# Seven layer norms of a fused transformer block: the epsilon moves from an addition behind the aggregate into the statistics tile

## The chip, the cores and the metric

The kernel runs on one core of one Trainium2 chip. The metric is device microseconds (us) of one execution; lower is better. One execution was also taken with the hardware profiler, and its trace is what the rows below come from.

## What is computed

Six residual sublayers on x of 4 sequences of 32 tokens, 128 wide, so 128 rows of 128 numbers, one row to a partition. The first and fourth also attend to a context of 4 x 512 rows. Each sublayer reads a layer norm of x without gain or bias:

```python
def _layernorm(x, axis=-1, eps=1e-05):
    m = jnp.mean(x, axis=axis, keepdims=True)
    v = jnp.var(x, axis=axis, keepdims=True)
    return (x - m) / jnp.sqrt(v + eps)
...
x = x + _L0_xattn_ref(_layernorm(x, axis=-1), ctx_1024, ...)
x = x + _L0_attn_ref(_layernorm(x, axis=-1), ...)
x = x + _L0_ffn_ref(_layernorm(x, axis=-1), ...)
x = x + _L1_xattn_ref(_layernorm(x, axis=-1), ctx_1024, ctx_1024, ...)
x = x + _L1_attn_ref(_layernorm(x, axis=-1), ...)
x = x + _L1_ffn_ref(_layernorm(x, axis=-1), ...)
```

Inside the second sublayer (differential attention) stands a seventh norm, of the attention's output, with gain and bias. The third sublayer (a mixture of 8 experts, the best 2 per token, computed densely) puts an RMS norm with weight `ln_w` on top of its layer norm, with the float32 machine epsilon under its root. The sixth is a mixture of 8 experts with one chosen, beside a shared one.

## The kernel before

Everything is float32 and one tile of 128 partitions; there is no loop over the data, the sublayers follow each other. The instructions of each engine are written out by hand in one block per engine, and named semaphores (`s["..."]`) order them between engines; a semaphore `v_step` orders VectorE's own dependent instructions. No scheduler moves anything.

- SyncE (L276 to L296) issues all input transfers at the start, then waits for the last result and stores it.
- TensorE transposes each normed tile (`turn_y`, L853 to L856), multiplies, and in between runs two kinds of work that nothing in the chain waits for at that moment: `fill` (L858), matmuls of a zero tile `blank`, and `bg` (L865), pieces of the fourth sublayer's key and value projection.
- ScalarE does the exponentials, gates and some copies out of PSUM.
- VectorE does the rest, the norms among it.
- GpSimd (POOL) sets some constants at the start and then computes the power -0.5 for each norm (`rsqrt`, L309 to L311), one exponential-like power (L318), and masks for the fourth sublayer.

A norm is `layernorm(k, n, src)` (L342 to L354). VectorE: `bn_stats` writes for each row six numbers into `st6[:, n, :]`: count, mean and sum of squared deviations of one half of the elements, then the same of the other half. `bn_aggr` makes mean and variance `mv[:, n, :]` out of them. A `tensor_scalar` on one number per row writes variance + EPS to `ve[:, k]`, which raises `var`. GpSimd waits for `var`, computes `rs = ve ** -0.5`, raises `rstd`. VectorE then computes `yN = (src - mean) * rs`, TensorE transposes it, VectorE copies the transposed tile to `yT`, and the sublayer's first matmuls start.

The norms by k: 0 (first sublayer, of `x0`), 1 (second), 2 (inside the second, written out at L498 to L508, where `tz` is computed while GpSimd works and the result is the new `xs[2]`), 3 (third, L512 to L522, where `tensor_scalar` L517 multiplies and adds, to fold both roots into one), 4, 5, 6 (the later sublayers). In 5 and 6 a function `meanwhile` puts one more VectorE instruction between the variance and the wait for `rs`. In the profile's rows tile names have lost their numbers: `st` is `st6`, `x` any `xs`.

Of the kernel before, what the change touches and what calls it, by code (L numbers as in the profile page):

```python
# [20 lines left out]
ALU = mybir.AluOpType  # L21
# [3 lines left out]
P = 128  # L25
B, L, D = 4, 32, 128
# [11 lines left out]
EPS = 1e-5  # L38
RMS_EPS = float(np.finfo(np.float32).eps)
# [46 lines left out]
def build(nc, A, out):  # L86
    with ExitStack() as ctx:
        def sb(name, shape, dt=F32):
            return ctx.enter_context(nc.sbuf_tensor(name, shape, dt))
# [6 lines left out]
        s = Sems()  # L96
# [26 lines left out]
        def cv(i):  # L123
            return col[:, i:i + 1]
# [10 lines left out]
        half = sb("half", [P, 1])  # L135
        blank = sb("blank", [P, P])
        euler = sb("euler", [P, 1])
        warm = sb("warm", [P, 1])
        st6 = sb("st6", [P, 6, 6])
        mv = sb("mv", [P, 6, 2])  # L140
        ve = sb("ve", [P, 8])
        rs = sb("rs", [P, 8])
        yN = sb("yN", [P, D])
        yT = sb("yT", [P, D])
        xs = [x0] + [sb(f"x{i}", [P, D]) for i in range(1, 7)]
# [74 lines left out]
        PS = ctx.enter_context(nc.psum_tensor("PS", [P, 8, 512], F32))  # L220
# [45 lines left out]
        def over_heads(engine, dst, inv):  # L266

            return engine.tensor_tensor(dst.rearrange("p (j h d) -> p j h d", j=NJ, h=HL),
                                        inv.unsqueeze(2).unsqueeze(3).broadcast_to([P, NJ, HL, DH]),
                                        mask_q.unsqueeze(1).unsqueeze(3).broadcast_to([P, NJ, HL, DH]), ALU.mult)  # L270
# [4 lines left out]
        @block.sync  # L275
        def _(sp):  # L276
            sp.dma_start(x0[:], A["x"]).then_inc(s["x_in"], 16)
            sp.dma_start(con[:], A["con"]).then_inc(s["con_in"], 16)
            sp.dma_start(w0[:, 0:2], A["w0"][:, 0:2]).then_inc(s["w0_in"], 16)
            sp.dma_start(col[:], A["col"]).then_inc(s["col_in"], 16)  # L280
            sp.dma_start(ctxT[:], A["ctxT"]).then_inc(s["ctxT_in"], 16)
            sp.dma_start(w0[:, 2:8], A["w0"][:, 2:8]).then_inc(s["w0_rest_in"], 16)
            sp.dma_start(ctxN[:], A["ctxN"]).then_inc(s["ctxN_in"], 16)
            sp.dma_start(w2[:], A["w2"]).then_inc(s["w2_in"], 16)
            sp.dma_start(w1[:], A["w1"]).then_inc(s["w1_in"], 16)
            sp.dma_start(row[:], A["row"].partition_broadcast(P)).then_inc(s["row_in"], 16)
            sp.dma_start(wr[:], A["wr"]).then_inc(s["wr_in"], 16)
            sp.dma_start(b2[:], A["b2"]).then_inc(s["b2_in"], 16)
            for e in range(0, E0N, 2):
                sp.dma_start(wab[:, e:e + 2], A["wab"][:, e:e + 2]).then_inc(s[f"wab{e}_in"], 16)  # L290
                sp.dma_start(wdn[:, e:e + 2], A["wdn"][:, e:e + 2]).then_inc(s[f"wdn{e}_in"], 16)
            sp.dma_start(wgu[:], A["wgu"]).then_inc(s["wgu_in"], 16)
            sp.dma_start(wdo[:], A["wdo"]).then_inc(s["wdo_in"], 16)
            sp.wait_ge(s["x"], 3)
            sp.dma_start(out, xs[6][:]).then_inc(s["out_done"], 16)
            sp.wait_ge(s["out_done"], 16)  # L296


        @block.gpsimd
        def _(g):  # L300
            g.memset(blank[:], 0.0).then_inc(s["blank"], 1)  # L301
            g.memset(half[:], -0.5).then_inc(s["half"], 1)
            g.memset(euler[:], float(np.e))
            for tile in (kb, vb):
                last = g.memset(tile[:], 0.0)
            last.then_inc(s["zeros"], 1)
            g.wait_ge(s["half"], 1)

            def rsqrt(k):  # L309
                g.wait_ge(s["var"], k + 1)  # L310
                g.tensor_tensor(rs[:, k:k + 1], ve[:, k:k + 1], half[:], ALU.pow).then_inc(s["rstd"], 1)  # L311

            rsqrt(0)
            rsqrt(1)
            rsqrt(2)
            rsqrt(3)
            g.wait_ge(s["tw_d"], 1)
            g.tensor_tensor(tw[:, 1:2], euler[:], tw[:, 0:1], ALU.pow).then_inc(s["tw_e"], 1)  # L318
            rsqrt(4)
            g.wait_ge(s["qxT"], 1)  # L320
            for b in range(1, B):
                g.tensor_tensor(qbx[:, b], qxT[:, b * L:(b + 1) * L].unsqueeze(1).broadcast_to([P, HL, L]),
                                mask_h.unsqueeze(2).broadcast_to([P, HL, L]), ALU.mult).then_inc(s["qbx"], 1)
            for b in range(B - 1):
                g.wait_ge(s["rx"], b + 1)
                if b >= 2:
                    g.wait_ge(s["ux_mm"], b - 1)
                over_heads(g, rmx[:, b % 2], rx[:, b]).then_inc(s["rmx"], 1)
            rsqrt(5)
            rsqrt(6)  # L330
# [3 lines left out]
        def _(v):  # L334
            steps = [0]

            def step():

                steps[0] += 1
                return steps[0]  # L340

            def layernorm(k, n, src, meanwhile=None):  # L342

                v.bn_stats(st6[:, n, :], src).then_inc(s["v_step"], 1)  # L344
                v.wait_ge(s["v_step"], step())
                v.bn_aggr(mv[:, n, :], st6[:, n, :]).then_inc(s["v_step"], 1)
                v.wait_ge(s["v_step"], step())
                v.tensor_scalar(ve[:, k:k + 1], mv[:, n, 1:2], EPS, None, ALU.add).then_inc(s["var"], 1)  # L348
                if meanwhile:
                    meanwhile()  # L350
                v.wait_ge(s["rstd"], k + 1)
                if n:
                    v.wait_ge(s["yN_turned"], n)
                v.tensor_scalar(yN[:], src, mv[:, n, 0:1], rs[:, k:k + 1], ALU.subtract, ALU.mult).then_inc(s["yN"], 1)  # L354


            v.wait_ge(s["x_in"], 16)
            layernorm(0, 0, xs[0][:])
            v.wait_ge(s["yN_turned"], 1)
            v.tensor_copy(yT[:], PS[:, 7, 0:P]).then_inc(s["yT"], 1)  # L360
# [61 lines left out]

            v.wait_ge(s["x"], 1)
            layernorm(1, 1, xs[1][:])
            v.wait_ge(s["yN_turned"], 2)
            v.tensor_copy(yT[:], PS[:, 7, 0:P]).then_inc(s["yT"], 1)
# [40 lines left out]
            for k in range(4):  # L467
                n, h = divmod(k, 2)
# [18 lines left out]
            for k in range(4):  # L487
                n, h = divmod(k, 2)
# [6 lines left out]

            v.wait_ge(s["a1_mm"], 1)
            a1 = PS[:, 2, 0:D]
            v.bn_stats(st6[:, 5, :], a1).then_inc(s["v_step"], 1)  # L498
            v.wait_ge(s["v_step"], step())
            v.bn_aggr(mv[:, 5, :], st6[:, 5, :]).then_inc(s["v_step"], 1)  # L500
            v.wait_ge(s["v_step"], step())
            v.tensor_scalar(ve[:, 2:3], mv[:, 5, 1:2], EPS, None, ALU.add).then_inc(s["var"], 1)
            v.wait_ge(s["gl"], 1)
            v.scalar_tensor_tensor(tz[:], a1, mv[:, 5, 0:1], gl[:], ALU.subtract, ALU.mult).then_inc(s["v_step"], 1)
            v.wait_ge(s["v_step"], step())
# [3 lines left out]


            v.wait_ge(s["x"], 2)
            v.bn_stats(st6[:, 2, :], xs[2][:]).then_inc(s["v_step"], 1)  # L512
            v.wait_ge(s["v_step"], step())
            v.bn_aggr(mv[:, 2, :], st6[:, 2, :]).then_inc(s["v_step"], 1)
            v.wait_ge(s["v_step"], step())

            v.tensor_scalar(ve[:, 3:4], mv[:, 2, 1:2], 1.0 + RMS_EPS, RMS_EPS * EPS, ALU.mult, ALU.add).then_inc(s["var"], 1)  # L517
            v.wait_ge(s["rstd"], 4)
            v.wait_ge(s["yN_turned"], 2)
            v.tensor_scalar(yN[:], xs[2][:], mv[:, 2, 0:1], rs[:, 3:4], ALU.subtract, ALU.mult).then_inc(s["yN"], 1)  # L520
            v.wait_ge(s["yN_turned"], 3)
            v.tensor_scalar(yT[:], PS[:, 7, 0:P], cv(C_LNW), None, ALU.mult).then_inc(s["yT"], 1)  # L522

            def route(n, bias):

# [63 lines left out]

            v.wait_ge(s["acc"], E0N + 1)  # L590
            layernorm(4, 3, xs[3][:])
            v.wait_ge(s["yN_turned"], 4)
            v.tensor_copy(yT[:], PS[:, 7, 0:P]).then_inc(s["yT"], 1)
# [686 lines left out]
```

## Time and profile before

| | us |
|---|---|
| median of 3 runs | 118.29 |
| lowest, highest | 117.87, 120.16 |
| the profiled execution | 118.63 |
| its span, first to last instruction | 116.5 |

The profiled execution lies 0.34 us above the median, and 2.13 us of it lie outside the span. PE is TensorE's matmuls, PEld its weight loads, DVE is VectorE, ACT ScalarE, POOL GpSimd. A number like L348 is a line of the kernel before.

### The profile page before, as it was taken

How to read it: one execution, taken by the hardware profiler on the slowest of the kernel's cores; microseconds unless marked ns; L12 is line 12 of the kernel's file. 1: busy time of each engine (PE TensorE's matmuls, PEld its weight loads, DVE VectorE, ACT ScalarE, POOL GpSimd, SP SyncE). 2: the span in 40 equal slices, each digit the busy share in tenths (PEclk: the TensorE clock that was granted, in tenths of full speed). 3: DMA queues.
4: the chain of work that ended last, by engine and by line, in shares of the span. 5: the costliest groups of instructions: out<-in, count | busy, mean ns of one | idle time of the engine just before them, and what ended most of it. 6: DMA issues, size and time to landing. Idle time of an engine off the chain costs nothing.

```text
span 116.5 us, 2583 instructions
## 1 busy us (share of the span) xinstructions
PE 102.4 (88%) x975; PEld 87.6 (75%) x975; DVE 68.6 (59%) x227; ACT 51.5 (44%) x137; POOL 8.5 (7%) x23
## 2 busy tenths in 40 slices
PE   6978979778996999999998895989967979999991
PEld 6965869677685999999995543656946758799991
DVE  0323485387862495744664849598975394454552
ACT  5002504678742334334682579595800763032220
POOL 6100000100011010000011210101001000100000
DMA  2899999999999000000000000000000000000000
GB/s 74 255 383 409 289 409 423 423 418 413 451 395 383 41 6 3 0 0 0 6 0 3 0 0 0 6 0 0 6 0 0 0 0 6 0 0 0 0 8 23
DMA packets 3197, 14.08 MB, mean 121 GB/s; under 512 B 617, under 2 KB 1137, under 8 KB 2161
## 3 DMA queue, kind: packets, MB, share of 16 engines
q1 hardware_dynamic: 3184, 13.91, 30.6%
q8 instruction: 8, 0.13, 0.4%
q14 instruction: 5, 0.03, 0.1%
HBM read 13.84 MB, written 0.07 MB: 119 GB/s over the span
## 4 chain that ended last, share of the span: by engine, by line
PE 57%; DVE 16%; issue 12%; DMA 6%; ACT 3%; POOL 2%; SPq 1%; POOLq 1%; DVEq 0%; ACTq 0%
PE PS L851 49%; DMA ctxT<-in_ctxT 6%; PE PS L1103 5%; DVE nmx L601 5%; POOL rs L311 2%; PE PS L856 1%; DVE yN L354 1%; ACT kb L739 1%; ACT vb L739 1%; DVE st L344 1%; PE PS L988 1%; ACT ex L773 1%; ACT xe L805 1%; DVE um L459 1%; DVE ctxT L611 1%
## 5 line engine op out<-in xcount | busy, mean ns | idle before, releaser
L851 PE MATMUL PS<-blank 128*128 128x128 f32 x106 | 18.3, 309 | 1.0 <-POOL blank L301 1.0
L851 PEld LDWEIGHTS PS<-blank 128*128 128x128 f32 x106 | 16.2, 223 | 2.1 <-POOL blank L301 1.0
L851 PE MATMUL PS<-yT,wab 128*128 128x128 f32 x128 | 15.8, 276 | 0.2 <-DVE yT L522 0.2
L798 ACT ACTIVATE sa<-PS,col 128x128 f32<-128x128 f32 x32 | 9.2, 367 | 13.7 <-PE PS L851 13.7
L851 PEld LDWEIGHTS PS<-yT,wab 128*128 128x128 f32 x128 | 14.9, 192 | 0.4 <-DVE yT L522 0.4
L805 ACT ACTIVATE xe<-PS,nmx 128x512 f32<-128x512 f32 x16 | 10.8, 686 | 6.7 <-DVE nmx L601 6.7
L545 DVE SCALAR_TENSOR_TENSOR hT<-PS,col,sa 128x128 f32<-128x128 f32 x32 | 9.1, 344 | 6.8 <-ACT sa L798 3.7
L1103 PE MATMUL PS<-con,xe 128*128 128x128 f32 x64 | 10.0, 284 | 2.2 <-ACT xe L805 1.4
L601 DVE TENSOR_REDUCE nmx<-PS 128x1 f32<-128x512 f32 x16 | 9.9, 684 | 3.3 <-PE PS L851 3.3
L1103 PEld LDWEIGHTS PS<-con,xe 128*128 128x128 f32 x64 | 6.8, 141 | 6.7 <-ACT xe L805 4.4
L851 PE MATMUL PS<-yT,wgu 128*128 128x128 f32 x72 | 9.5, 278 | 0.2 <-DVE yT L685 0.2
L851 PEld LDWEIGHTS PS<-yT,wgu 128*128 128x128 f32 x72 | 8.7, 192 | 0.4 <-DVE yT L685 0.4
L311 POOL TENSOR_TENSOR rs<-ve,half 128x1 f32<-128x1 f32 x7 | 3.8, 549 | 69.5 <-DVE ve L348 55.7
L845 ACT ACTIVATE sa<-PS 128x256 f32<-128x256 f32 x9 | 3.4, 383 | 12.3 <-PE PS L851 12.3
L851 PE MATMUL PS<-wdn,hT 128*128 128x128 f32 x64 | 8.4, 277 | 0.0
L851 PEld LDWEIGHTS PS<-wdn,hT 128*128 128x128 f32 x64 | 7.7, 192 | 0.1
L739 ACT ACTIVATE kb<-PS 32x128 f32<-32x128 f32 x12 | 3.2, 268 | 7.7 <-PE PS L851 7.6
L851 PE MATMUL PS<-wdo,hT 128*128 128x128 f32 x36 | 5.4, 278 | 0.0
L851 PE MATMUL PS<-ctxT,w 128*128 128x128 f32 x36 | 5.4, 291 | 0.0
L851 PEld LDWEIGHTS PS<-wdo,hT 128*128 128x128 f32 x36 | 4.7, 192 | 0.2 <-DVE hT L694 0.2
L851 PEld LDWEIGHTS PS<-ctxT,w 128*128 128x128 f32 x36 | 4.6, 192 | 0.2 <-issue 0.2
L851 PE MATMUL PS<-kx,wab 32*128 32x512 f32 x32 | 4.6, 639 | 0.1
(200 smaller groups left out, 157.6 us busy)
## 6 DMA issues: line engine op xcount, KB each, us to landing
wab<-in_wab SPq DMA_DIRECT2D x4, 1024.0 KB, 16.0
wgu<-in_wgu SPq DMA_DIRECT2D x1, 2304.0 KB, 24.9
wdn<-in_wdn SPq DMA_DIRECT2D x4, 512.0 KB, 16.2
wdo<-in_wdo SPq DMA_DIRECT2D x1, 1152.0 KB, 27.0
ctxT<-in_ctxT SPq DMA_DIRECT2D x1, 1024.0 KB, 6.4
ctxN<-in_ctxN SPq DMA_DIRECT2D x1, 1024.0 KB, 9.0
w<-in_w SPq DMA_DIRECT2D x1, 512.0 KB, 9.8
w<-in_w SPq DMA_DIRECT2D x1, 384.0 KB, 6.9
```

The lines of the kernel that those rows point to most:

```text
L311: g.tensor_tensor(rs[:, k:k + 1], ve[:, k:k + 1], half[:], ALU.pow).then_inc(s["rstd"], 1)
L344: v.bn_stats(st6[:, n, :], src).then_inc(s["v_step"], 1)
L354: v.tensor_scalar(yN[:], src, mv[:, n, 0:1], rs[:, k:k + 1], ALU.subtract, ALU.mult).then_inc(s["yN"], 1)
L459: return v.tensor_tensor(dst.rearrange("p b (g d) -> p b g d", d=DH), u[:, :, 0:D].rearrange("p b (g d) -> p b g d", d=DH), norm.rearrange ...
L545: v.scalar_tensor_tensor(hT[:, e % 2, f], PS[:, ab_banks(e, f)[1], f * P:(f + 1) * P], cv(C_B1B + n), sa[:, n % 4], ALU.add, ALU.mult).the ...
L601: v.tensor_reduce(nmx[:, n:n + 1], PS[:, n % NJ, :], AX, ALU.max, negate=True).then_inc(s["nmx"], 1)
L739: last = a.activation(dst[r, :, q], src[r], ACT.Copy)
L798: a.activation(sa[:, n % 4], PS[:, ab_banks(e, f)[0], f * P:(f + 1) * P], ACT.Silu, bias=cv(C_B1A + n)).then_inc(s["sa"], 1)
L805: a.activation(xe[:, n % 3], PS[:, n % NJ, :], ACT.Exp, bias=nmx[:, n:n + 1], accum_out=smx[:, n:n + 1]).then_inc(s["xe"], 1)
L845: a.activation(sa1[:, n % 3], PS[:, n % 4, 0:256].rearrange("p (f t) -> p f t", f=FC1), ACT.Silu).then_inc(s["sa1"], 1)
L851: return t.matmul(o, lhsT, rhs, start=start, stop=stop, skip_group_check=True)
L1103: last = t.transpose(PS[:, bank, c * P:(c + 1) * P], xe[:, n % 3, c * P:(c + 1) * P], ident)
```

## The change

The statistics tile gets three further numbers per norm. They form a third triple whose count and mean are zero and whose third number is 128 times the constant (for norm 3: 128 x RMS_EPS x EPS / (1 + RMS_EPS)), set by GpSimd at the start. `bn_stats` writes the first six as before, `bn_aggr` reads all nine, and its variance then holds the constant. The `tensor_scalar` that wrote `ve` is gone in all seven norms, the tile `ve` with it; `bn_aggr` raises `var` itself and GpSimd reads `mv[:, n, 1:2]`. The factor 1 + RMS_EPS of norm 3 moves as its power -0.5 into the second operation of the instruction that writes `yT`. VectorE waits for the new semaphore `eps` ahead of the first norm.

```diff
--- before.py
+++ after.py
@@ -136,9 +136,8 @@
         blank = sb("blank", [P, P])
         euler = sb("euler", [P, 1])
         warm = sb("warm", [P, 1])
-        st6 = sb("st6", [P, 6, 6])
+        st6 = sb("st6", [P, 6, 9])
         mv = sb("mv", [P, 6, 2])
-        ve = sb("ve", [P, 8])
         rs = sb("rs", [P, 8])
         yN = sb("yN", [P, D])
         yT = sb("yT", [P, D])
@@ -300,6 +299,10 @@
         def _(g):
             g.memset(blank[:], 0.0).then_inc(s["blank"], 1)
             g.memset(half[:], -0.5).then_inc(s["half"], 1)
+            g.memset(st6[:, :, 6:8], 0.0)
+            g.memset(st6[:, 0:2, 8:9], D * EPS)
+            g.memset(st6[:, 3:6, 8:9], D * EPS)
+            g.memset(st6[:, 2, 8:9], D * RMS_EPS * EPS / (1.0 + RMS_EPS)).then_inc(s["eps"], 1)
             g.memset(euler[:], float(np.e))
             for tile in (kb, vb):
                 last = g.memset(tile[:], 0.0)
@@ -307,8 +310,9 @@
             g.wait_ge(s["half"], 1)
 
             def rsqrt(k):
+                n = (0, 1, 5, 2, 3, 4, 5)[k]
                 g.wait_ge(s["var"], k + 1)
-                g.tensor_tensor(rs[:, k:k + 1], ve[:, k:k + 1], half[:], ALU.pow).then_inc(s["rstd"], 1)
+                g.tensor_tensor(rs[:, k:k + 1], mv[:, n, 1:2], half[:], ALU.pow).then_inc(s["rstd"], 1)
 
             rsqrt(0)
             rsqrt(1)
@@ -341,11 +345,9 @@
 
             def layernorm(k, n, src, meanwhile=None):
 
-                v.bn_stats(st6[:, n, :], src).then_inc(s["v_step"], 1)
+                v.bn_stats(st6[:, n, 0:6], src).then_inc(s["v_step"], 1)
                 v.wait_ge(s["v_step"], step())
-                v.bn_aggr(mv[:, n, :], st6[:, n, :]).then_inc(s["v_step"], 1)
-                v.wait_ge(s["v_step"], step())
-                v.tensor_scalar(ve[:, k:k + 1], mv[:, n, 1:2], EPS, None, ALU.add).then_inc(s["var"], 1)
+                v.bn_aggr(mv[:, n, :], st6[:, n, :]).then_inc(s["var"], 1)
                 if meanwhile:
                     meanwhile()
                 v.wait_ge(s["rstd"], k + 1)
@@ -354,6 +356,7 @@
                 v.tensor_scalar(yN[:], src, mv[:, n, 0:1], rs[:, k:k + 1], ALU.subtract, ALU.mult).then_inc(s["yN"], 1)
 
 
+            v.wait_ge(s["eps"], 1)
             v.wait_ge(s["x_in"], 16)
             layernorm(0, 0, xs[0][:])
             v.wait_ge(s["yN_turned"], 1)
@@ -495,11 +498,10 @@
 
             v.wait_ge(s["a1_mm"], 1)
             a1 = PS[:, 2, 0:D]
-            v.bn_stats(st6[:, 5, :], a1).then_inc(s["v_step"], 1)
-            v.wait_ge(s["v_step"], step())
-            v.bn_aggr(mv[:, 5, :], st6[:, 5, :]).then_inc(s["v_step"], 1)
-            v.wait_ge(s["v_step"], step())
-            v.tensor_scalar(ve[:, 2:3], mv[:, 5, 1:2], EPS, None, ALU.add).then_inc(s["var"], 1)
+            v.bn_stats(st6[:, 5, 0:6], a1).then_inc(s["v_step"], 1)
+            v.wait_ge(s["v_step"], step())
+            v.bn_aggr(mv[:, 5, :], st6[:, 5, :]).then_inc(s["var"], 1)
+            v.wait_ge(s["var"], 3)
             v.wait_ge(s["gl"], 1)
             v.scalar_tensor_tensor(tz[:], a1, mv[:, 5, 0:1], gl[:], ALU.subtract, ALU.mult).then_inc(s["v_step"], 1)
             v.wait_ge(s["v_step"], step())
@@ -509,17 +511,14 @@
 
 
             v.wait_ge(s["x"], 2)
-            v.bn_stats(st6[:, 2, :], xs[2][:]).then_inc(s["v_step"], 1)
-            v.wait_ge(s["v_step"], step())
-            v.bn_aggr(mv[:, 2, :], st6[:, 2, :]).then_inc(s["v_step"], 1)
-            v.wait_ge(s["v_step"], step())
-
-            v.tensor_scalar(ve[:, 3:4], mv[:, 2, 1:2], 1.0 + RMS_EPS, RMS_EPS * EPS, ALU.mult, ALU.add).then_inc(s["var"], 1)
+            v.bn_stats(st6[:, 2, 0:6], xs[2][:]).then_inc(s["v_step"], 1)
+            v.wait_ge(s["v_step"], step())
+            v.bn_aggr(mv[:, 2, :], st6[:, 2, :]).then_inc(s["var"], 1)
             v.wait_ge(s["rstd"], 4)
             v.wait_ge(s["yN_turned"], 2)
             v.tensor_scalar(yN[:], xs[2][:], mv[:, 2, 0:1], rs[:, 3:4], ALU.subtract, ALU.mult).then_inc(s["yN"], 1)
             v.wait_ge(s["yN_turned"], 3)
-            v.tensor_scalar(yT[:], PS[:, 7, 0:P], cv(C_LNW), None, ALU.mult).then_inc(s["yT"], 1)
+            v.tensor_scalar(yT[:], PS[:, 7, 0:P], cv(C_LNW), (1.0 + RMS_EPS) ** -0.5, ALU.mult, ALU.mult).then_inc(s["yT"], 1)
 
             def route(n, bias):
```

POOL at the start of the program, before; `st`, `kb`, `vb` are the statistics and two tiles of zeros, `half` the exponent:

```order
L301 MEMSET blank 128x128
L302 MEMSET half 128x1
L303 MEMSET euler 128x1
L305 MEMSET kb 128x1024
L305 MEMSET vb 128x528
L311 ISA
L311 TENSOR_TENSOR rs<-ve,half 128x1 [waits var,half]
```

and now:

```order
L300 MEMSET blank 128x128
L301 MEMSET half 128x1
L302 MEMSET st 128x6x2
L303 MEMSET st 128x2
L304 MEMSET st 128x3
L305 MEMSET st 128x1
L306 MEMSET euler 128x1
L308 MEMSET kb 128x1024
L308 MEMSET vb 128x528
L315 ISA
L315 TENSOR_TENSOR rs<-mv,half 128x1 [waits var,half]
```

Four small memsets stand behind `half` and ahead of `euler`; the powers read `mv`.

DVE at norms 2 and 3, before:

```order
L498 BN_STATS st<-PS 128x6 [waits a1_mm]
L500 BN_AGGR mv<-st 128x2 [waits v_step]
L502 TENSOR_SCALAR ve<-mv 128x1 [waits v_step]
L504 SCALAR_TENSOR_TENSOR tz<-PS,mv,gl 128x128 [waits gl]
L508 SCALAR_TENSOR_TENSOR x<-tz,rs,xb 128x128 [waits rstd,xb,v_step]
L512 BN_STATS st<-x 128x6 [waits x]
L514 BN_AGGR mv<-st 128x2 [waits v_step]
L517 TENSOR_SCALAR ve<-mv 128x1 [waits v_step]
L520 TENSOR_SCALAR yN<-x,mv,rs 128x128 [waits yN_turned,rstd]
L522 TENSOR_SCALAR yT<-PS,col 128x128 [waits yN_turned]
```

and now:

```order
L501 BN_STATS st<-PS 128x6 [waits a1_mm]
L503 BN_AGGR mv<-st 128x2 [waits v_step]
L506 SCALAR_TENSOR_TENSOR tz<-PS,mv,gl 128x128 [waits gl,var]
L510 SCALAR_TENSOR_TENSOR x<-tz,rs,xb 128x128 [waits rstd,xb,v_step]
L514 BN_STATS st<-x 128x6 [waits x]
L516 BN_AGGR mv<-st 128x2 [waits v_step]
L519 TENSOR_SCALAR yN<-x,mv,rs 128x128 [waits yN_turned,rstd]
L521 TENSOR_SCALAR yT<-PS,col 128x128 [waits yN_turned]
```

The two writes of `ve` are gone; `tz` now waits for `var`, which the aggregate raises. At the other five norms one instruction is gone in the same place. PE, ACT and SP keep their instructions and their order.

## Rows read from the trace of the kernel before

**Rows 1.** Cores: span and mean granted TensorE clock.
```profile
core 0: 116.5 us, clock 1.000
```

**Rows 2.** Chain that ended last: start us, us, what; norm 1, and one later piece.
```profile
19.91 0.19 DVE mv L346
...
20.13 0.17 DVE ve L348
20.30 0.07 issue
20.36 0.56 POOL rs L311
...
89.17 10.34 issue
```

**Rows 3.** Instructions on tile ve: duration ns min/median/max, first and last start us.
```profile
L311 POOL TENSOR_TENSOR rs<-ve,half x7: 547/547/553, 3.5 to 99.5; 128x1 f32<-128x1 f32 x7
L348 DVE TENSOR_SCALAR ve<-mv x5: 153/154/155, 3.2 to 99.3; 128x1 f32<-128x1 f32 x5
L502 DVE TENSOR_SCALAR ve<-mv x1: 154/154/154, 33.2 to 33.2; 128x1 f32<-128x1 f32 x1
```

**Rows 4.** Timeline, norms 2 and 6: start us, us, engine line [idle before <-releaser].
```profile
33.15 0.15 DVE L502 TENSOR_SCALAR ve<-mv 128x1 f32<-128x1 f32 x1
33.23 0.34 DVE L504 SCALAR_TENSOR_TENSOR tz<-PS,mv,gl 128x128 f32<-128x128 f32 x1
33.39 0.55 POOL L311 TENSOR_TENSOR rs<-ve,half 128x1 f32<-128x1 f32 x1 [12.47 <-DVE ve L502]
...
99.09 0.18 DVE L346 BATCH_NORM_AGGREGATE mv<-st 128x2 f32<-128x6 f32 x1
...
99.55 0.55 POOL L311 TENSOR_TENSOR rs<-ve,half 128x1 f32<-128x1 f32 x1 [10.37 <-DVE ve L348]
```

**Rows 5.** Groups of VectorE by form: xcount | busy us, mean ns | idle before us.
```profile
L611 DVE COPY ctxN<-PS 128x512 f32<-128x512 f32 x4 | 2.7, 680 | 0.0
...
L346 DVE BATCH_NORM_AGGREGATE mv<-st 128x2 f32<-128x6 f32 x5 | 0.9, 182 | 0.2
...
L569 DVE TENSOR_SCALAR oh<-con,idf,tw 128x8 f32<-128x8 f32 x1 | 0.3, 291 | 0.0
...
L366 DVE COPY qbk<-PS 128x1 f32<-128x1 f32 x1 | 0.1, 148 | 0.0
```

**Rows 6.** Timeline, TensorE ahead of the transposes of norms 1, 3, 4, 5 and 6.
```profile
21.35 0.33 PE L856 MATMUL PS<-con,yN 128*128 128x128 f32 x1 [0.35 <-DVE yN L354]
...
36.22 0.33 PE L856 MATMUL PS<-con,yN 128*128 128x128 f32 x1 [0.78 <-DVE yN L520]
...
61.82 0.33 PE L856 MATMUL PS<-con,yN 128*128 128x128 f32 x1 [0.40 <-DVE yN L354]
...
89.67 0.33 PE L856 MATMUL PS<-con,yN 128*128 128x128 f32 x1 [0.56 <-DVE yN L354]
...
98.45 1.87 PEld L851 LDWEIGHTS PS<-blank 128*128 128x128 f32 x16
98.56 1.95 PE L851 MATMUL PS<-blank 128*128 128x128 f32 x16
...
100.59 0.14 PEld L856 LDWEIGHTS PS<-con,yN 128*128 128x128 f32 x1 [0.27 <-DVE yN L354]
```

**Rows 7.** Timeline, the start of the program.
```profile
0.91 0.10 POOL L303 MEMSET euler<- 128x1 f32 x1
0.94 0.95 POOL L305 MEMSET kb<- 128x1024 f32 x1
...
2.67 0.29 DVE L344 BATCH_NORM_STATS2 st<-x 128x6 f32<-128x128 f32 x1 [2.67 <-DMA x<-in_x]
...
9.06 0.16 PEld L851 LDWEIGHTS PS<-ctxT,qpT 128*32 128x32 f32 x8 [1.24 <-DMA ctxT<-in_ctxT]
```

**Rows 8.** DMA, 40 equal slices of the span (2.91 us each), GB/s moved.
```profile
GB/s 74 255 383 409 289 409 423 423 418 413 451 395 383 41 6 3 0 0 0 6 0 3 0 0 0 6 0 0 6 0 0 0 0 6 0 0 0 0 8 23
```

## The prediction

> **What bounds the kernel now.** I read the cores' line first: one core, and the granted clock is 1.000 over the whole span, the upper of TensorE's two levels (2.4 GHz) [rows 1]. No stretch of the span owes its length to the lower one, and a change of 0.2 us in the waits gives no reason to expect it to.
>
> Next I read the chain of waits, because the change touches single instructions of 0.15 us, which no share of busy time would show. At norm 1 the chain runs through the aggregate `mv`, the addition `ve`, a gap, and the power on POOL [rows 2]. The reader should see that nothing else stands between 19.91 and 20.36: each instruction waits for the one before. The chain's view loses its thread once, a piece of 10.34 us called issue from 89.17 on [rows 2], so for norm 6 I took the timeline instead: aggregate at 99.09, power at 99.55 [rows 4], the same pattern. Norms 1 to 6 all stand in such a row of single steps, between the last product of one sublayer and the first of the next. Norm 0 does not: its results are ready before the context arrives (below).
>
> Then I asked whether the instruction behind the norm, the transpose on TensorE, is really waiting, or held by fills and background pieces ahead of it in its queue. In front of norms 1, 3, 4 and 5 TensorE is idle for 0.35, 0.78, 0.40 and 0.56 us, released by `yN` each time [rows 6]. In front of norm 6 the weight load is idle for 0.27 us [rows 6].
>
> Last, the transfers. They run at some 400 GB/s for 13 slices, to about 38 us, and hardly after [rows 8]. What could be set by absolute time and not by the chain is the start of the program, up to the context's arrival.
>
> **The change part by part.**
>
> *The addition leaves the chain, six times.* Before, from the start of the aggregate to the start of the power: 20.36 - 19.91 = 0.45 us [rows 2], and 99.55 - 99.09 = 0.46 us [rows 4]. It is made of the aggregate's 0.182 [rows 5], a gap of 20.13 - 19.91 - 0.182 = 0.038 us to the addition, the addition's 0.154 [rows 3], and 20.36 - 20.13 - 0.154 = 0.076 us until POOL starts. Now it is the aggregate, and POOL's gap behind it: 0.182 + 0.076 = 0.258 us. That takes 0.192 us off each norm: the addition and the gap ahead of it.
>
> *The aggregate reads nine numbers and not six.* The trace has no aggregate of nine. From below: it costs nothing more, if the aggregate's time is all fixed. A better number comes from the slope of VectorE: a copy of 512 columns takes 680 ns, one of 1 column 148 ns [rows 5], so 532 / 511 = 1.04 ns for each further column, and three more cost 3 ns. From above: the longest VectorE instruction with a handful of columns is `oh` at 291 ns [rows 5]; an aggregate as long would leave 0.45 - 0.291 - 0.076 = 0.08 us to gain. I take 3 ns, because the six-column aggregate at 182 ns is near the 148 ns of a one-column copy, so it has no large price per column. The bounds stay in the range. The gap to POOL is the other unknown, as POOL now waits for another kind of instruction. At best it is as short as the gap between two VectorE instructions, 0.038 and not 0.076: 0.038 us more per norm.
>
> Per norm 0.192 - 0.003 = 0.189 us, and for norms 1 to 6 it is 6 x 0.189 = 1.13 us. With the bounds: 6 x 0.08 = 0.5 us at the least and 6 x (0.192 + 0.038) = 1.4 us at the most.
>
> The Trainium skill, page "VectorE: DVE Perf Modes", section on the TRN2 errata, has a table that prices a VectorE instruction from SBUF at 58 cycles plus its columns, at 0.96 GHz. By that the addition is (58 + 1) / 0.96 = 61 ns, and six of them 0.37 us, a third of my sum. The addition's row shows 154 ns, and the chain pays a gap beside it, so the trace does not agree; the same section also reports a measured fixed term of about 150 cycles, and that one the row bears out.
>
> *Is the gain used behind the norm?* `yN` comes 0.19 us earlier, at norm 3 by 0.38 (norm 2 is inside the same sublayer and ends in the `x` that norm 3 reads). TensorE's idle times of 0.35, 0.78, 0.40, 0.56 and 0.27 us [rows 6] are each longer than 0.19, and the 0.78 longer than 0.38. Only norm 6 is close: weight loads of the fills end at 98.45 + 1.87 = 100.32, and the transpose would start at 100.59 - 0.19 = 100.40. But the last fill matmul's modelled end is 98.56 + 1.95 = 100.51 [rows 6]. If that end held the transpose, norm 6 would keep 0.08 and not 0.19. Matmuls overlap with the load behind them elsewhere, so I count it full.
>
> *Norm 2's `tz`.* It ran beside the addition, from 33.23 to 33.57, while POOL worked from 33.39 to 33.94 [rows 4]. It now waits for the aggregate through `var`, starts near 33.15, and ends before POOL does, near 33.75. POOL stays the last wait; the cost is nothing.
>
> *Norms 5 and 6, the instruction in between.* It runs while POOL works, and still does: 0.55 us of power [rows 4] over some 0.28. Nothing.
>
> *Norm 3's factor.* The multiply goes into the second slot of an instruction that is issued anyway. Nothing, or a few ns.
>
> *Four more memsets and a wait on `eps`.* They are small, and POOL starts such memsets 0.03 us apart (0.91 and 0.94 [rows 7]). So `eps` is raised near 1.1 us, while VectorE waits for the transfer of x until 2.67 [rows 7]. Queued behind the wait is all of VectorE's work; the cover is 1.5 us, and behind it TensorE waits 1.24 us more for the context [rows 7]. The two zero tiles end 0.1 us later, and the power of norm 0 stands behind them, at 3.5 [rows 3]. Cost nothing. By the same 1.24 us, norm 0's own 0.19 us gains nothing.
>
> *What is late next.* Behind each norm the same chain goes on: transpose, copy, products, all relative to `yN`. The transfers are over by about 38 us [rows 8], and no transfer is waited for behind the start, so none turns up as a new bound when norms 1 to 3 bring the third sublayer forward by 0.57 us.
>
> The sum against the profiled execution: 118.63 - 1.13 = 117.50 us, span 115.4. That execution is 0.34 above the median of the runs shown, so I forecast the median: 118.29 - 1.13 = 117.16, given as 117.2.
>
> **The rivals.**
>
> *A small instruction costs less than it lasts.* At norm 2, `tz` starts 33.23 - 33.15 = 0.08 us after the addition's start [rows 4], so VectorE overlaps the heads of two instructions. If the removed addition is worth only these 0.08 us, six give 0.5 us: 117.8. The same comes out if the nine-number aggregate lasts 291 ns. For it: the overlap is real. Against it: in the chain the addition waits for the aggregate's end and POOL for the addition's [rows 2], and `tz` waited for neither. The price of the Trainium skill's page would give 117.9 and belongs to this case.
>
> *The aggregate becomes slow (this ends slower).* Place: the same six steps. If three triples cost a second pass, the aggregate would last 0.22 + 0.182 = 0.40 us. It decides from 0.45 - 0.076 = 0.374 us of aggregate on; at 0.40 each norm loses 0.03 us, in all 0.17: 118.5. For it: an odd number of triples is a form that the trace does not show. Against: 182 ns for six numbers against 148 for a copy of one leaves 34 ns that could double.
>
> *TensorE's fills hold norm 6.* The fill's 8 matmuls end at 100.51 by the profile. Then 0.11 us of the sum is lost: 117.3.
>
> *The change does not do what it says.* A triple with count zero might be left out by the aggregate, and the constant would be missing. The time would be the forecast's, as the instructions stay.
>
> **How the numbers follow.** The forecast, with a count-zero triple honoured or not, 0.80; the fills at norm 6, 0.05; the cheap addition or the half-slow aggregate, 0.08; the slow aggregate, 0.04; more than 1.4 us off, 0.03. The three runs before spread from 117.87 to 120.16, so a median of a few runs may stray by some 0.4 us, more upward. The range reaches from 117.16 - 0.27 (all of the upper bound) - 0.4 = 116.5 up to 118.3, which takes in the 117.8 of the first rival with the same stray. A measurement of this kernel can tell about 2% from no change, which is 2.4 us. All cases lie within it; only stray leads out: faster 0.03, same 0.95, slower 0.02.
>
> **What would show it.** In the profile after: the aggregate at 182 to 190 ns reading 128x9, POOL starting 0.26 us after the aggregate's start, seven VectorE instructions fewer, TensorE's idle ahead of the transposes shorter by 0.19 (norm 3: 0.38, norm 6: down to 0.08), and a span of 115.4. The prediction is wrong in its main step if the aggregate lasts over 0.2 us or the gap to POOL grows; wrong in its cover if a transpose waits for fills; wrong in its frame if the time between two norms changes.

## The result and the profile after

| | before | changed |
|---|---|---|
| median us | 118.43 (4 runs, 117.87 to 120.16) | 117.06 (4 runs, 116.66 to 117.30) |
| the profiled execution | 118.63 | 117.30 |
| its span | 116.5 | 115.4 |

The ratio to before is 0.9895, with a 95% interval of 0.9853 to 0.9937: 0.6 to 1.5% faster, less than the 2% that the prediction took for what a measurement can tell. The forecast was 117.2. The medians hold every execution, while the ratios leave out those in a slower state, over 1.5% above the fastest of their kernel, here the 120.16 of before. Between the medians lie 1.37 us, where the prediction had 1.13.

The two profiled executions differ by 1.33 us, 1.1 of it in the span. Part of the spread between executions is in the landing of the last store, which came 1.5 to 1.6 us after the issue in nine of the twelve profiles here and 2.7 to 3.2 us after it in three; where it matters below, I compare a stretch that holds neither this store nor the arrival of the inputs.

The chain of waits of the changed kernel at norm 1 (start us, us, what), to be laid beside [rows 2]:

```profile
19.56 0.30 DVE st L348
19.86 0.02 issue
19.89 0.20 DVE mv L350
20.09 0.07 issue
20.16 0.56 POOL rs L315
20.72 0.03 issue
20.75 0.36 DVE yN L356
```

The addition and one gap are gone. From the aggregate's start to the power's it is now 20.16 - 19.89 = 0.27 us and not 0.45. The instructions on tile `mv` (duration ns min/median/max, first and last start us):

```profile
L315 POOL TENSOR_TENSOR rs<-mv,half x7: 547/547/553, 3.4 to 98.5; 128x1 f32<-128x1 f32 x7
L350 DVE BATCH_NORM_AGGREGATE mv<-st x5: 195/195/196, 3.0 to 98.2; 128x2 f32<-128x9 f32 x5
```

The aggregate reads nine numbers in 195 ns, where six took 182 [rows 5]. The power is what it was [rows 3]. Norms 2 and 6 in the timeline (start us, us, engine line), to be laid beside [rows 4]:

```profile
32.73 0.20 DVE L503 BATCH_NORM_AGGREGATE mv<-st 128x2 f32<-128x9 f32 x1
...
32.97 0.35 DVE L506 SCALAR_TENSOR_TENSOR tz<-PS,mv,gl 128x128 f32<-128x128 f32 x1
33.01 0.55 POOL L315 TENSOR_TENSOR rs<-mv,half 128x1 f32<-128x1 f32 x1 [12.30 <-DVE mv L503]
...
98.18 0.20 DVE L350 BATCH_NORM_AGGREGATE mv<-st 128x2 f32<-128x9 f32 x1
98.30 0.25 DVE L680 COPY x<-PS 128x128 f32<-128x128 f32 x1
98.46 0.55 POOL L315 TENSOR_TENSOR rs<-mv,half 128x1 f32<-128x1 f32 x1 [10.19 <-DVE mv L350]
```

`tz` ends at 33.32, before the power at 33.56, as forecast. TensorE ahead of the transposes, to be laid beside [rows 6]:

```profile
21.15 0.33 PE L855 MATMUL PS<-con,yN 128*128 128x128 f32 x1 [0.17 <-DVE yN L356]
...
35.66 0.33 PE L855 MATMUL PS<-con,yN 128*128 128x128 f32 x1 [0.43 <-DVE yN L519]
...
61.09 0.33 PE L855 MATMUL PS<-con,yN 128*128 128x128 f32 x1 [0.23 <-DVE yN L356]
...
88.77 0.33 PE L855 MATMUL PS<-con,yN 128*128 128x128 f32 x1 [0.38 <-DVE yN L356]
...
97.54 1.87 PEld L850 LDWEIGHTS PS<-blank 128*128 128x128 f32 x16
97.65 1.95 PE L850 MATMUL PS<-blank 128*128 128x128 f32 x16
...
99.50 0.14 PEld L855 LDWEIGHTS PS<-con,yN 128*128 128x128 f32 x1
```

The four waits of norms 1, 3, 4 and 5 shrank by 0.18, 0.35, 0.17 and 0.18 us and none is gone. At norm 6 no wait is shown any more. Its `yN` starts at 99.04 and not 100.13, and from there to the transpose's weight load it is 0.46 us in both kernels (99.50 - 99.04 and 100.59 - 100.13): the fills take nothing from the gain. The transpose starts 0.10 us ahead of the modelled end of the fills (97.65 + 1.95 = 99.60), so that end does not hold it. The start of the program, to be laid beside [rows 7]:

```profile
0.91 0.11 POOL L302 MEMSET st<- 128x12 f32 x1
...
1.08 0.95 POOL L308 MEMSET kb<- 128x1024 f32 x1
...
9.03 0.16 PEld L850 LDWEIGHTS PS<-ctxT,qpT 128*32 128x32 f32 x8 [1.28 <-DMA ctxT<-in_ctxT]
```

The four memsets cost 0.14 us on POOL. TensorE waits for the context 0.04 us longer than before, 1.28 us and not 1.24, so most of norm 0's gain was lost ahead of that wait. Norm 0's transpose in the kernel before:

```profile
0.99 3.78 PE L851 MATMUL PS<-blank 128*128 128x128 f32 x16 [0.99 <-POOL blank L301]
...
4.11 0.35 DVE L354 TENSOR_SCALAR yN<-x,mv,rs 128x128 f32<-128x128 f32 x1 [0.74 <-POOL rs L311]
...
4.60 0.45 PE L856 MATMUL PS<-con,yN 128*128 128x128 f32 x1
```

and in the changed kernel:

```profile
0.99 3.78 PE L850 MATMUL PS<-blank 128*128 128x128 f32 x16 [0.99 <-POOL blank L300]
...
3.94 0.35 DVE L356 TENSOR_SCALAR yN<-x,mv,rs 128x128 f32<-128x128 f32 x1 [0.74 <-POOL rs L315]
...
4.40 0.18 PEld L855 LDWEIGHTS PS<-con,yN 128*128 128x128 f32 x1
...
4.56 0.42 PE L855 MATMUL PS<-con,yN 128*128 128x128 f32 x1
```

`yN` starts 0.17 us earlier, the transpose's matmul 0.04. Ahead of it in TensorE's queue stand the sixteen passes of the opening fills. In the kernel before and the changed one, each run once more, `yN` starts at 3.96 and 3.86 and the matmul at 4.57 in both. That the fills hold it there is read from these times; no run changed the opening fills.

For the rest I read three times off each trace: the start of norm 1's `bn_stats`, the start of VectorE's last instruction, and their difference, the stretch. Norms 1 to 6 lie in it; the input transfers that vary and the last store do not.

| kernel | context's first product | norm 1's bn_stats | last VectorE start | stretch | time outside the span |
|---|---|---|---|---|---|
| before | 9.06 | 19.58 | 114.20 | 94.62 | 2.13 (the profiled execution) |
| before, again | 8.07 | 18.60 | 113.22 | 94.62 | 2.09 to 2.16 |
| changed | 9.03 | 19.56 | 113.11 | 93.55 | 1.86 to 1.93 |
| changed, again | 8.57 | 19.09 | 112.66 | 93.57 | 1.84 to 1.91 |

The same stretch cut at the starts of the `bn_stats` instructions, in us:

| kernel | norm 1 to 2 | 2 to 3 | 3 to 4 | 4 to 5 | 5 to 6 | 6 to the last VectorE start |
|---|---|---|---|---|---|---|
| before | 13.02 | 1.85 | 25.61 | 27.78 | 10.92 | 15.44 |
| changed | 12.84 | 1.67 | 25.43 | 27.61 | 10.74 | 15.26 |

Each piece is shorter by 0.17 or 0.18 us, and holds one norm.

### The profile page after: what moved, and what is told of

Read it like the earlier page. It is cut to its first block, busy times and chain, and to the rows that moved or that the text cites. A ratio compares the mean times of both kernels' runs of the same rounds, so it can differ in the third digit from the quotient of the medians.

```text
span 115.4 us, 2582 instructions
## 1 busy us (share of the span) xinstructions
PE 102.3 (89%) x975; PEld 87.9 (76%) x975; DVE 67.7 (59%) x220; ACT 51.5 (45%) x137; POOL 8.7 (8%) x27
## 4 chain that ended last, share of the span: by engine, by line
PE 63%; DVE 18%; DMA 6%; ACT 5%; issue 3%; POOL 2%; SPq 1%; DVEq 0%; ACTq 0%
PE PS L850 54%; DMA ctxT<-in_ctxT 6%; PE PS L1102 5%; DVE nmx L600 5%; POOL rs L315 2%; ACT kb L738 2%; PE PS L855 1%; DVE ex L442 1%; DVE mx L440 1%; DVE um L462 1%; DVE yN L356 1%; ACT vb L738 1%; DVE st L348 1%; PE PS L987 1%; ACT ex L772 1%
## 5 line engine op out<-in xcount | busy, mean ns | idle before, releaser
L315 POOL TENSOR_TENSOR rs<-mv,half 128x1 f32<-128x1 f32 x7 | 3.8, 549 | 68.3 <-DVE mv L350 54.9
```

The source lines that it names most:

```text
L315: g.tensor_tensor(rs[:, k:k + 1], mv[:, n, 1:2], half[:], ALU.pow).then_inc(s["rstd"], 1)
```

## The experiments

My theory: each of norms 1 to 6 is worth the addition and the gap ahead of it, 0.192 us, less what the wider aggregate costs, 0.013; norm 0 is worth nothing. The rivals are those of the prediction: a small instruction is worth less than it lasts, the aggregate is what grows, fills hold the transpose. Five triples, the delayed norm 0 and the ten fills ran once each, so for them only the traces are read.

**The changed kernel once more.**

> The changed kernel once more, beside the others of this call. By the traces so far the stretch from norm 1's bn_stats to the last VectorE instruction is the kernel's own (before 94.62, changed 93.55 us), while the context's arrival (8.1 to 9.2 us) and the landing of the final store (1.5 or 3.1 us after its issue) vary from run to run. So 93.55 us again within 0.05, and a ratio to before of 0.991 within 0.004, its spread coming from the two transfers. If instead the 1.07 us between the kernels were itself run-to-run variation, the stretch would differ by some tenths.

Measured: stretch 93.57 us; ratio 0.9878 (0.9831 to 0.9924). The stretch repeats to 0.02 us in the two profiles, and the 1.07 us are no variation between executions.

**The kernel before once more.**

> The kernel before, unchanged, under a label of its own. If the tenths between the ratio of a whole run and the chain's stretch are variation of the two transfers and of what lies outside the span, the stretch from norm 1's bn_stats to the last VectorE instruction is 94.62 us again within 0.05 and the ratio is 1.000 within some 0.004. If the time outside the span (2.13 us here, 1.75 to 1.98 in the changed kernels) belongs to the program, it is 2.1 to 2.2 again.

Measured: stretch 94.62 us, the same to the hundredth, although the context's first product started 1.0 us earlier. The row of that product:

```profile
8.07 0.16 PEld L851 LDWEIGHTS PS<-ctxT,qpT 128*32 128x32 f32 x8
```

No wait for the context stands behind it, where the first profile had 1.24 us [rows 7]. So the cover of norm 0 is not fixed: in this execution TensorE came to the product no earlier than the context did.

Ratio 1.0018 (0.9982 to 1.0055). Outside the span: 2.09 to 2.16 us in twelve executions.

**The wide aggregate alone**, with the addition kept:

```diff
-        st6 = sb("st6", [P, 6, 6])
+        st6 = sb("st6", [P, 6, 9])
...
+            g.memset(st6[:, :, 6:9], 0.0).then_inc(s["eps"], 1)
...
-                v.bn_stats(st6[:, n, :], src).then_inc(s["v_step"], 1)
+                v.bn_stats(st6[:, n, 0:6], src).then_inc(s["v_step"], 1)
```

> The kernel before with only the wide aggregate: a third triple of zeros is read by each of the seven aggregates, and the addition stays in the chain. My theory from the profile of the change: the three further numbers cost 13 ns per aggregate (195 instead of 182), so six norms on the chain make it 0.08 us slower than before (span 116.6), and the time from the start of the aggregate to the start of the power is 0.46 to 0.47 us and not 0.45. Rival: the 13 ns came from the aggregate's other consumer (its semaphore goes to GpSimd now) and not from its width; then the aggregate stays at 182 ns here and the span at 116.5.

The instruction rows on `mv` in this kernel:

```profile
L347 DVE BATCH_NORM_AGGREGATE mv<-st x5: 195/195/198, 3.0 to 98.5; 128x2 f32<-128x9 f32 x5
L349 DVE TENSOR_SCALAR ve<-mv x5: 153/153/154, 3.2 to 98.7; 128x1 f32<-128x1 f32 x5
```

Measured: the aggregate takes 195 ns with its semaphore still going to VectorE, so the 13 ns are the width's. Stretch 113.63 - 18.93 = 94.70, 0.08 more than before, as expected. The span missed its 116.6: it is 117.5, because the last store landed 3.1 us after its issue. The ratio, 0.9967 (0.9913 to 1.0021), rests on four of thirteen executions and says nothing on 0.08 us. So I ran it again.

> The kernel before with only the wide aggregate, once more. In its first call 9 of 13 executions lay 1.6 us above the others, and the profiled one showed the final store landing 3.1 us after its issue and not 1.5. If that belongs to the program, most executions lie high again; if it is a matter of the chip and the moment, the share changes, and an undisturbed median is 118.3 within 0.3: 0.08 above before.

Measured: stretch 114.07 - 19.36 = 94.71; ratio 1.003 (0.999 to 1.0069). The median was 118.49. Three of twelve executions lay a microsecond or more above it, as in the kernel before run again (119.36, 119.89 and 120.25 against a median of 118.28), so the nine high ones of thirteen do not belong to this program. The late store is less clear: both profiles of this kernel have one (after 3.1 and 2.7 us), neither of the two of before. Why a store is late no run here shows.

**Two additions in place of one**, the second waiting for the first:

```diff
-                v.tensor_scalar(ve[:, k:k + 1], mv[:, n, 1:2], EPS, None, ALU.add).then_inc(s["var"], 1)
+                v.tensor_scalar(ve[:, k:k + 1], mv[:, n, 1:2], EPS, None, ALU.add).then_inc(s["v_step"], 1)
+                v.wait_ge(s["v_step"], step())
+                v.tensor_scalar(vf[:, k:k + 1], ve[:, k:k + 1], 0.0, None, ALU.add).then_inc(s["var"], 1)
```

> The kernel before with a second addition (of zero) behind the first in all seven norms, each waiting for the one ahead. If a small VectorE instruction in the chain is worth its duration and the gap ahead of it, six norms add 6 x 0.192 = 1.15 us: ratio 1.010, span 117.6 to 117.7. Rival: VectorE overlaps the heads of two small instructions and one is worth only 0.08 us; then 0.5 us: ratio 1.004, span 117.0. Norm 0 adds nothing by both.

Norm 1 in its timeline:

```profile
19.80 0.18 DVE L347 BATCH_NORM_AGGREGATE mv<-st 128x2 f32<-128x6 f32 x1
20.02 0.15 DVE L349 TENSOR_SCALAR ve<-mv 128x1 f32<-128x1 f32 x1
...
20.20 0.15 DVE L351 TENSOR_SCALAR vf<-ve 128x1 f32<-128x1 f32 x1
20.44 0.55 POOL L312 TENSOR_TENSOR rs<-vf,half 128x1 f32<-128x1 f32 x1 [16.07 <-DVE vf L351]
```

Measured: stretch 115.25 - 19.47 = 95.78, 1.16 more than before, 0.193 for each of six norms. The cheap small instruction of 0.08 us is out. So is the estimate of 61 ns that the prediction worked out by the table of the Trainium skill, page "VectorE: DVE Perf Modes", section on the TRN2 errata. The whole runs missed: ratio 1.0165 (1.0118 to 1.0213) and span 119.2 where 1.010 and 117.7 were expected; in the profiled execution some 1.6 us of the span are the store, which landed after 3.2 us and not 1.5. The excess of the ratio itself stays unexplained. The time outside the span, which comes up again below, is 1.77 to 1.82 us in four of the six executions and 2.74 and 2.94 in two.

**Five triples**: three added ones and not one.

```diff
-        st6 = sb("st6", [P, 6, 9])
+        st6 = sb("st6", [P, 6, 15])
...
+            g.memset(st6[:, :, 9:15], 0.0)
```

> The changed kernel with three added triples per norm in place of one: 15 numbers to an aggregate; only the first added triple holds the constant. If each triple costs the same 13 ns (4.3 ns per number), the aggregate lasts 195 + 26 = 221 ns and the span grows by 6 x 0.026 = 0.16 us against the changed kernel. If a number costs 1.04 ns, as a column of a copy does, and the rest of the 13 ns is a single step between two and more triples, it lasts 201 ns and the span grows by 0.04 us.

```profile
L351 DVE BATCH_NORM_AGGREGATE mv<-st x5: 222/223/223, 3.0 to 98.5; 128x2 f32<-128x15 f32 x5
```

Measured: 223 ns, 14 for each triple past the third, 4.6 per number. Stretch 113.43 - 19.69 = 93.74, 0.19 over the changed kernel (0.16 expected). So within 6 to 15 numbers the aggregate has a price per triple, more than four times a copy's per column (1.04 ns), and no step.

**Norms 4 to 6 alone**: the others keep six numbers and the addition.

```diff
-                v.bn_aggr(mv[:, n, :], st6[:, n, :]).then_inc(s["var"], 1)
+                if k > 3:
+                    v.bn_aggr(mv[:, n, :], st6[:, n, :]).then_inc(s["var"], 1)
+                else:
+                    v.bn_aggr(mv[:, n, :], st6[:, n, 0:6]).then_inc(s["v_step"], 1)
+                    v.wait_ge(s["v_step"], step())
+                    v.tensor_scalar(ve[:, k:k + 1], mv[:, n, 1:2], EPS, None, ALU.add).then_inc(s["var"], 1)
```

> The change at norms 4, 5 and 6 alone; norms 0 to 3 keep the aggregate of six numbers and the addition. If each norm on the chain is worth its own 0.175 to 0.18 us and nothing is given back between them, 3 x 0.18 = 0.53 us come off: span 116.0, ratio 0.9955. Rival: the gain behind the context's arrival is made up at norms 1 to 3, where transfers still run; then less than 0.3 us come off here.

Measured: stretch 112.94 - 18.83 = 94.11, 0.51 less than before: half the change gives half the gain. The three pieces up to norm 4's `bn_stats` are as long as before (13.03, 1.85 and 25.60 us), the three behind it as in the changed kernel (27.62, 10.75 and 15.26). By the whole run one would have said otherwise: ratio 0.9915 (0.9882 to 0.9948), 1.0 us for an expected 0.53, span 115.3 for 116.0. Two other things were in it: in the profiled execution the context's first product started at 8.06 and not 9.06, and the time outside the span was 1.89 to 1.98 us and not 2.13.

**Norm 0 delayed** by eight dependent additions:

```diff
+                    for i in range(8):
+                        v.wait_ge(s["v_step"], step())
+                        last = v.tensor_scalar(vd[:, i:i + 1], vd[:, i - 1:i] if i else mv[:, n, 1:2], 0.0, None, ALU.add)
+                        last.then_inc(s["v_step"] if i < 7 else s["var"], 1)
```

> The changed kernel with eight more dependent additions at norm 0 alone, between its aggregate and its power. If norm 0 lies under the wait for the context with some 1.3 us of cover, 8 x 0.19 = 1.5 us use that up: TensorE's wait for the context is gone or near zero, the context's first product starts at about 9.3 us whenever the context came before that, and everything later keeps its distances. If norm 0 were on the chain, the product would start at 10.5. If the start of the program is held by more than these two, it starts at 9.03 still.

```profile
4.78 0.56 POOL L316 TENSOR_TENSOR rs<-vd,half 128x1 f32<-128x1 f32 x1 [2.27 <-DVE vd L357]
...
6.00 0.61 PE L858 MATMUL PS<-blank 128*128 128x128 f32 x4
...
8.70 0.16 PEld L858 LDWEIGHTS PS<-ctxT,qpT 128*32 128x32 f32 x8
```

Measured: the power of norm 0 came 1.43 us later than in the changed kernel (4.78 for 3.35), TensorE's wait for the context is gone, and the product started at 8.70. From there on the distances are as always: `bn_stats` of norm 1 at 19.22, 10.52 us behind, stretch 112.79 - 19.22 = 93.57. So a norm 0 that is 1.43 us late costs nothing behind the product: 8.70 lies within the 8.02 to 9.16 of the other profiles. The 9.3 I expected missed by 0.6, because the delay shrank on the way. At the transpose's matmul it was 1.31 us (5.87 for 4.56). In the changed kernel the four fill passes behind it took 1.06 us at 4.78, here the same four took 0.61 at 6.00, and the next four's weight loads started 0.98 us later (6.83 for 5.85). In the changed kernel TensorE came to the product at 9.03 - 1.28 = 7.75, so the delay was 0.95 us there, less than that profile's wait; the context must have come before 8.70 in this execution. These passes change from the long to the short time somewhere between 4 and 7 us, and not at the same point in each execution (below).

**Ten fills ahead of norm 6's transpose** and not eight:

```diff
-FILL = dict(..., o3=8, y6=1)
+FILL = dict(..., o3=10, y6=1)
```

> The changed kernel with ten fills and not eight ahead of norm 6's transpose. In the changed kernel the fills' weight loads end 0.09 us ahead of the transpose. If the loads are what holds TensorE, two more fills (2 x 0.223 us) hold the transpose by 0.446 - 0.09 = 0.36 us: from the start of norm 6's yN to the start of the transpose it takes 0.82 us and not 0.46. If the modelled end of the last fill matmul counted, it had already held the transpose in the changed kernel and the delay here would be the whole 0.45 us: 0.91.

```profile
97.03 2.31 PEld L850 LDWEIGHTS PS<-blank 128*128 128x128 f32 x20
97.13 2.40 PE L850 MATMUL PS<-blank 128*128 128x128 f32 x20
...
98.53 0.41 DVE L356 TENSOR_SCALAR yN<-PS,mv,rs 128x128 f32<-128x128 f32 x1 [0.50 <-POOL rs L315]
99.26 0.14 PEld L855 LDWEIGHTS PS<-con,yN 128*128 128x128 f32 x1
99.37 0.27 PE L855 MATMUL PS<-con,yN 128*128 128x128 f32 x1
99.37 0.30 PEld L850 LDWEIGHTS PS<-blank 128*128 128x128 f32 x2
99.48 0.39 PE L850 MATMUL PS<-blank 128*128 128x128 f32 x2
99.68 0.29 DVE L684 COPY yT<-PS 128x128 f32<-128x128 f32 x1 [0.74 <-PE PS L855]
```

Measured: from `yN`'s start to the transpose's matmul 0.84 us and to its load 0.73, on either side of the 0.82 expected; to the copy `yT` 1.15. In the changed kernel run again `yN` starts at 98.59 and `yT` at 99.42: 0.83. So the delay at the copy is 0.32 us for 0.446 us of fills: by the copy a rest of 0.13 us of cover was left in the changed kernel, near the 0.09 of the loads. That the modelled end had held it already is out: the whole 0.45 us would have come through.

**`yN` of norms 5 and 6 from SBUF**, a version on top of the change:

```diff
+                v.tensor_copy(xs[4][:], src).then_inc(s["x4"], 1)
...
-            layernorm(6, 5, x5, keep)
+            layernorm(6, 5, x5, keep, lambda: near(5))
```

(`near(n)` waits for the copy and gives `xs[n]` as the source of `yN`.)

> The changed kernel, in which norms 5 and 6 compute yN from a copy of x in SBUF that VectorE makes while GpSimd computes the power (norm 6 had the copy already, norm 5 gets one more), and not from PSUM. yN from SBUF lasted 0.346 and from PSUM 0.410 us, so each of the two norms gives 0.064 us: the stretch from norm 5's bn_stats to the last VectorE instruction falls from 26.00 to 25.87 us. If the two copies at norm 5 last longer than the power, it is 0.064 or less. In whole runs 0.13 us are 0.1% and below what can be told.

```profile
86.44 0.20 DVE L350 BATCH_NORM_AGGREGATE mv<-st 128x2 f32<-128x9 f32 x1
86.55 0.25 DVE L650 TENSOR_TENSOR tz<-PS,row 128x128 f32<-128x128 f32 x1
86.72 0.28 DVE L651 COPY x<-PS 128x128 f32<-128x128 f32 x1
87.30 0.35 DVE L358 TENSOR_SCALAR yN<-x,mv,rs 128x128 f32<-128x128 f32 x1 [0.30 <-POOL rs L315]
```

Measured: from norm 5's `bn_stats` at 86.11 to the last instruction at 111.98 it is 25.87 us, where the changed kernel has 113.11 - 87.11 = 26.00: the 0.13 expected. Both copies fit beside the power, with 0.30 us to spare at norm 5. Ratio to before 0.9887 (0.9854 to 0.9921), not to be told from the changed kernel's.

## Why the prediction came out

- *The bound, and how many norms lie on it.* Right. Six steps of one length are in the chain, and the half change gives half. Norm 0 gained nothing, as forecast, but not by the one reason I gave, the 1.24 us of wait for the context in one profile. That wait varies: it is 0.64 to 1.41 us in ten profiles and absent in one of the kernel before, besides the run that delayed norm 0. And the matmul of norm 0's transpose is held before that, at 4.56 or 4.57 us in three of the four profiles of the two kernels, by all appearance by the opening fills: in the execution without the wait it started at 4.57 too, so an earlier norm 0 would have had nothing to gain there either. I had asked of the other norms whether fills hold the transpose, and not of this one.
- *What leaves the chain, 0.192 us a norm.* Right: a second addition costs 0.193.
- *The wider aggregate, 3 ns.* This is the term that was mis-sized. It is 13 ns: the aggregate's 195 ns lie outside the 182 to 190 that I named, though under the 0.2 us at which I would have called the main step wrong. With it the sum of six is 1.07 us and not 1.13. I took the slope of a copy; the aggregate's own is 4.6 ns per number. My argument, that 182 ns are near the 148 of a one-column copy, could have given the size: 34 ns for six numbers is up to 5.7 each.
- *The gap to POOL.* The same as before: 20.16 - 19.89 - 0.195 = 0.075 us.
- *The cover behind the norm.* Right for 1, 3, 4 and 5. At norm 6 nothing was lost, and the spare is some 0.1 us.
- *`tz`, the instructions in between, the memsets, the wait on `eps`.* Right: nothing. The memsets took 0.14 us of POOL where it was not waited for.
- *The time outside the span.* I carried 2.13 us over unchanged. That step failed: it is 1.84 to 1.93 in the changed kernel, and 0.23 of the 1.33 us between the profiled executions come from it. It does not follow the number of VectorE instructions: the kernel with `yN` from SBUF has 221 and 1.75 to 1.83 us, the changed one 220, the wide aggregate alone 227 and 2.11 to 2.35, and the two additions 234 and in most executions 1.77 to 1.82. As that last kernel has the addition and one more, nothing here puts the 0.23 us down to the addition's removal. Their cause stays open.
- *The rivals.* The cheap small instruction fell to the second addition, the slow aggregate to its rows at nine and fifteen numbers, the fills to the ten fills. That the constant might be left out was not separated; it would not change the time.

The two misses have opposite signs, 0.06 us too much and 0.23 too little, and the kernel before measured 118.43 us with a fourth execution where the forecast started from 118.29. The median of four runs landed 0.1 us below the forecast; that closeness is partly chance.

## What to carry to other kernels

In this chain of dependent small instructions one is worth its duration and the gap ahead of it, 0.19 us, though it only adds a constant or even zero; look for a neighbour in the chain that can take the work at a few nanoseconds, as the aggregate took a constant at 13. Price the neighbour's growth by its own kind of instruction. Where whole runs spread by more than the gain, read a stretch of the trace that leaves out the transfers at both ends: here it repeated to 0.02 us, and told 0.08 us apart where the ratio's interval was 1% wide.

## What was not expected of the hardware

- The aggregate lasts 182, 195 and 223 ns at 6, 9 and 15 numbers: 13 to 14 ns per triple.
- The last store of 64 KB lands 1.5 to 1.6 us after its issue in nine profiles and 2.7 to 3.2 in three. The context's product started between 8.02 and 9.16 us in kernels whose transfers are the same.
- The time outside the span differs between programs, 1.75 to 1.83 us in the one with `yN` from SBUF and 2.11 to 2.35 in the wide aggregate alone. Within the two additions it is 1.8 us or over 2.7.
- The sixteen opening passes of fills take 3.78 us and the sixteen ahead of norm 6 1.95, so the early ones last about twice as long. The first four behind norm 0's transpose, near 4.8 us of the program, took 1.06 us in both profiles of before, 0.73 in the changed kernel run again and 0.61 in the wide aggregate's first; the next four, near 6, took 0.69 and 1.06 in the two profiles of before, one program; from about 7 us on four take 0.69 in all of these. The granted clock is shown as 1.000 over the span [rows 1] and in each microsecond from 4 to 8 as well. That no stretch owes its length to the lower level rests on this record alone; what makes the difference stays open.
